# Attention inside a fused 8-core block: the maxima as eight block-diagonal operand rows written by VectorE, the mask folded into the reciprocals

**Profiler page.** One profiled execution on the slowest core, in us unless ns is written; L12 is line 12 of the kernel. 1 busy time (PEld: TensorE's weight loads), 2 busy tenths in 40 slices (PEclk: granted clock), 3 DMA queues, 4 the chain that ended last, 5 costly groups with the idle time before them and its releaser, 6 DMA issues. The chain is left out here.

```text
span 455.7 us, 5226 instructions; the slowest of 8 cores (436.4 to 455.7 us)
## 1 busy us (share of the span) xinstructions
PE 376.6 (83%) x1692; PEld 269.5 (59%) x1692; DVE 283.4 (62%) x464; ACT 176.2 (39%) x318; POOL 171.2 (38%) x158
## 2 busy tenths in 40 slices
PE   1595795969899999999984889996876969759797
PEld 1484684848788888888864644542343423248585
DVE  3585999977536372715383796772744642686862
ACT  2253202135324422323032296772544636624370
POOL 5476586419103121203026270084142340423922
PEclk9997987889999999999997798997988879858999
DMA  5999864304953635202025537673536341071331
GB/s 138 196 185 326 200 146 133 139 1 135 349 139 103 208 93 200 69 1 70 23 101 127 142 116 205 171 192 93 143 93 151 77 115 60 13 276 38 148 124 61
DMA packets 25863, 60.36 MB, mean 132 GB/s; under 512 B 4702, under 2 KB 4958, under 8 KB 25064
## 3 DMA queue, kind: packets, MB, share of 16 engines
q1 hardware_dynamic: 23815, 54.77, 42.4%
q10 hardware_dynamic: 2021, 5.25, 4.1%
HBM read 50.69 MB, written 9.08 MB: 131 GB/s over the span
## 5 line engine op out<-in xcount | busy, mean ns | idle before, releaser
L1399 DVE TENSOR_REDUCE att_nmax<-att_psS 128x1 f32<-128x512 f32 x128 | 80.6, 683 | 46.4 <-PE att_psS L1344 46.3
L1277 ACT ACTIVATE att_pt<-att_psB 128x512 f32<-128x512 f32 x128 | 70.1, 601 | 57.9 <-PE att_psB L1355 48.5
L1355 PE MATMUL att_psB<-att_qk 128*128 128x512 f32 x128 | 57.5, 456 | 19.6 <-DMA att_qk<-att_mrow 18.7
L391 PE MATMUL mix_psY<-mix_kv,mix_skew 128*128 128x288 f32 (+3 forms) x256 | 52.9, 371 | 16.4 <-DMA mix_skew<-taps_pad 10.0
L1344 PE MATMUL att_psS<-att_qk 128*128 128x512 f32 x128 | 61.4, 481 | 6.1 <-DMA att_qk<-att_lay 5.7
L391 PEld LDWEIGHTS mix_psY<-mix_kv,mix_skew 128*128 128x128 f32 x256 | 46.9, 221 | 22.6 <-issue 14.1
L681 POOL TENSOR_TENSOR moe_hid<-moe_hid,cwb 128x512 f32<-128x512 f32 x12 | 19.0, 1589 | 82.4 <-DVE moe_hid L908 61.8
L1344 PEld LDWEIGHTS att_psS<-att_qk 128*128 128x128 f32 x128 | 27.3, 215 | 38.3 <-issue 14.3
L1355 PEld LDWEIGHTS att_psB<-att_qk 128*128 128x128 f32 x128 | 26.8, 212 | 34.8 <-DMA att_qk<-att_mrow 21.1
L908 DVE TENSOR_TENSOR moe_hid<-moe_psU,moe_act_g 128x512 f32<-128x512 f32 x15 | 10.3, 689 | 50.5 <-issue 31.3
L1297 PE MATMUL att_psO<-att_pt,att_va 128*32 128x512 f32 x224 | 33.2, 670 | 0.7 <-ACT att_pt L1277 0.5
(11 more groups left out here) (276 smaller groups left out, 839.7 us busy)
## 6 DMA issues: line engine op xcount, KB each, us to landing
mix_skew<-taps_pad SPq DMA_DIRECT2D x32, 256.0 KB, 5.1
att_qk<-att_lay SPq DMA_DIRECT2D x15, 416.0 KB
gu_raw<-in_moe_gu SPq DMA_DIRECT2D x4, 1536.0 KB, 7.5
ffn_gu_raw<-in_ffn_gu SPq DMA_DIRECT2D x16, 256.0 KB, 3.5
ffn_gu_raw<-in_ffn_gu SPq DMA_DIRECT2D x8, 512.0 KB, 5.9
moe_dn_raw<-in_moe_dn SPq DMA_DIRECT2D x5, 768.0 KB, 4.7
cwb<-cw_rows SPq DMA_DIRECT2D x12, 256.0 KB
att_lay<-moe_k_hi SPq DMA_DIRECT2D x8, 256.0 KB, 7.3
```

What stands on the lines that cost most here:

```text
L391: mm = pe.matmul(psY[h % 4][:, lag * PAIRS:LB * PAIRS], skew[:, h % SKEWS, lag * P:(lag + 1) * P], kv[:, g % 2, h % QUAD, 0:LB - lag, :].r ...
L1277: act.activation(pt[:, e % PTS, k, j, :], psB[(8 * e + i) % 3][:], ACT.Exp).then_inc(exp_ok, 1)
L1355: pe.matmul(psB[n % 3][:], qk[:, e % SLOTS, 1, j, cols], qk[:, e % SLOTS, 0, j, :], start=True, stop=True).then_inc(b_ok, 1)
L1399: dve.tensor_reduce(nmax[:, u % 2, j, k:k + 1], psS[n % 3][:], AX.X, ALU.max, negate=True).then_inc(max_ok, 1)
```

**Timings so far.**

| | us |
|---|---|
| time, median of 3 runs | 458.35 (455.26 to 459.42) |
| span of the profiled execution, slowest of 8 cores | 455.7 |
| spans of the 8 cores | 436.4 to 455.7 |
| PE busy | 376.6 (83%) |
| VectorE (DVE) busy | 283.4 (62%) |
| ScalarE (ACT) busy | 176.2 (39%) |
| GpSimd (POOL) busy | 171.2 (38%) |

**Reference program.**

```python
x = x + tanh(g_xattn[0]) * _L0_xattn_ref(ctx, ctx, _layernorm(x), ssm_kernel, D, 8)   # "mix"
x = x + tanh(g_ffn[0]) * _L0_ffn_ref(_layernorm(x), ...)                             # "moe"
x = x + tanh(g_xattn[1]) * _L1_xattn_ref(_layernorm(x), ctx, mask, mask, ...)        # "att"
x = x + tanh(g_ffn[1]) * _L1_ffn_ref(_layernorm(x), gate_up_proj, down_proj)         # "ffn"

def _L1_xattn_ref(target, source, target_mask, source_mask, Wq, bq, Wk, bk, Wv, bv):
    q, k, v = ...                       # projections, (b, 16 heads, 16, 512)
    dot = einsum('bhdt,bhds->bhts', q, k) / sqrt(HEAD_DIM)
    mask = target_mask[:, :, :, None] * source_mask[:, :, None, :]
    dot = mask * dot - (1.0 - mask) * NEG
    amap = softmax(dot, axis=-1) * mask
    return einsum('bhts,bhds->bhdt', amap, v)
```

**Modification.** The operand tile gets eight rows for maxima, at its lowest partitions, instead of one row behind the others: row (j, k) holds the maxima of head j in the columns of block k and zeros elsewhere, and the other operand has ones in all eight rows. VectorE writes them all with one product of the turned maxima in PSUM, repeated, and a corner of the identity, repeated; ScalarE's copy and the DMA go. The operand fill moves 60 rows instead of 52. The mask is multiplied into the reciprocals of the denominators (128x16) by VectorE and no longer into the outputs (128x512) by GpSimd; the outputs keep four buffers and are divided in place. The steps of the outputs of the first five groups are each placed later, and GpSimd's work is put in another order.

```diff
@@ -44,8 +44,10 @@
 GROUPS = BC * AH // GH
 UNITS = BC * AH // 2
 NEG = 1.0e6
-HI, MASK, MAX = 0, 3 * HD, 3 * HD + 3
-QROWS = MAX + 1
+MAX, MAXROWS = 0, 8
+HI = MAX + MAXROWS
+MASK = HI + 3 * HD
+QROWS = MASK + 4
 FOLD = 16
 
 
...
@@ -638,7 +640,9 @@
                 if u == 1:
                     for b in range(BC):
                         for side in range(2):
-                            sp.dma_start(lay[b, side, MASK:MASK + 4], mrows[b, side].unsqueeze(1).broadcast_to((4, AH, L))).then_inc(s["mlay_out"], 16)
+                            sp.dma_start(lay[b, side, MASK:QROWS], mrows[b, side].unsqueeze(1).broadcast_to((4, AH, L))).then_inc(s["mlay_out"], 16)
+                            sp.dma_start(lay[b, side, MAX:MAX + MAXROWS], bass.AP(tensor=mrows.tensor, offset=((b * 2 + side) * 4 + 3) * L,
+                                                                                 ap=[[0, MAXROWS], [0, AH], [1, L]])).then_inc(s["mlay_out"], 16)
...
@@ -1008,7 +1012,7 @@
         for e in range(2):
             for n, shape in (("gu", [P, LB, 2 * FI]), ("dn", [P, LB, L])):
                 raw_then_low(nc, both, f, n, e, shape)
-        osb = keep("att_osb", [P, 2, L]); yo = keep("att_yo", [P, 2, L]); rec = keep("att_rec", [P, L])
+        osb = keep("att_osb", [P, OUTS, L]); rec = keep("att_rec", [P, L])
...
             bv = sb("bv", [P, C]); mcg = sb("mcg", [P, BC, LB])
-            nmax = sb("nmax", [P, 2, 2, LB]); mrow = sb("mrow", [2 * LB, 2, P], F32R)
-            den = sb("den", [P, FOLD]); rden = sb("rden", [P, FOLD])
-            rec_rows = nc.dram_tensor("att_rec_rows", (GH, L), F32, kind="Internal").ap()
+            nmax = sb("nmax", [P, 2, MAXROWS])
+            den = sb("den", [P, FOLD]); rden = sb("rden", [P, FOLD]); mden = sb("mden", [P, BC, FOLD])
+            rec_rows = nc.dram_tensor("att_rec_rows", (2, GH, L), F32, kind="Internal").ap()
...
-
-            eng.wait_ge(mcopy_ok, u + 1)
-            eng.dma_start(qk[MAX:MAX + 1, u % SLOTS, 0].bitcast(F32), mrow[:, u % 2, :].bitcast(F32)).then_inc(max_in[u % 2], 16)
-
         @block.sync
         def _(sp):
             sp.dma_start(bv[:], d["b_v"].broadcast_to((P, C))).then_inc(bv_in, 16)
             sp.dma_start(mcol[:], d["mask_t"]).then_inc(mc_in, 16)
-            sp.wait_ge(s["mlay_out"], 16 * 2 * BC)
+            for b in range(BC):
+                sp.dma_start(mden[:, b, :], bass.AP(tensor=d["mask"].tensor, offset=b * L, ap=[[0, GH], [FOLD, L // FOLD], [1, FOLD]])).then_inc(md_in, 16)
+            sp.wait_ge(s["mlay_out"], 16 * 2 * 2 * BC)
             for u in range(SLOTS):
                 sp.wait_ge(zeros_ok[u], 2)
                 fill(sp, u)
...
-                sp.dma_start(den[:], osb[HD:P:2 * HD, g % 2, :]).then_inc(den_in, 16)
+                sp.dma_start(den[:], osb[HD:P:2 * HD, g % OUTS, :]).then_inc(den_in, 16)
 
             def factors(g):
 
                 sp.wait_ge(rden_ok, g + 1)
-                if g > 0:
-                    sp.wait_ge(rec_in, 16 * g)
-                sp.dma_start(rec_rows.rearrange("h (q c) -> (h q) c", c=FOLD), rden[:]).then_inc(rden_out, 16)
+                if g > 1:
+                    sp.wait_ge(rec_in, 16 * (g - 1))
+                sp.dma_start(rec_rows[g % 2].rearrange("h (q c) -> (h q) c", c=FOLD), rden[:]).then_inc(rden_out, 16)
 
             def repeated(g):
                 sp.wait_ge(rden_out, 16 * (g + 1))
                 if g > 0:
                     sp.wait_ge(y_ok, g)
-                sp.dma_start(rec[:], bass.AP(tensor=rec_rows.tensor, offset=0, ap=[[L, GH], [0, 2 * HD], [1, L]])).then_inc(rec_in, 16)
+                sp.dma_start(rec[:], bass.AP(tensor=rec_rows.tensor, offset=g % 2 * GH * L, ap=[[L, GH], [0, 2 * HD], [1, L]])).then_inc(rec_in, 16)
 
             def store(g):
 
                 sp.wait_ge(y_ok, g + 1)
                 for h in range(GH):
                     p0 = (g * GH + h) * HD // FE
-                    sp.dma_start(f["xa"][p0:p0 + HD // FE], yo[2 * HD * h:2 * HD * h + HD, g % 2, :]).then_inc(y_out[g % 2], 16)
+                    sp.dma_start(f["xa"][p0:p0 + HD // FE], osb[2 * HD * h:2 * HD * h + HD, g % OUTS, :]).then_inc(y_out[g], 16)
 
             for b in range(BC):
                 sp.wait_ge(s["rows2_out"][b], 16 * KC)
             n = 0
             for e in range(UNITS):
                 for i in (0, 4):
-                    if i == 4 and FIRST_MAXIMA <= e + 1 < UNITS:
-                        maxima_in(sp, e + 1)
                     if i == 4 and e == 1:
                         spill_second(1)
                     if i == 0 and 1 < e < UNITS - SLOTS + 1:
@@ -1140,14 +1139,16 @@
                         sp.wait_ge(b_ok, 8 * e + i + 1)
                         load(n)
                         n += 1
-                    if i == 0 and e % 2 == 0 and 3 <= e // 2 < BY_DMA + 3:
-                        repeated(e // 2 - 3)
+                    if i == 0 and e % 2 == 0 and 4 <= e // 2 < BY_DMA + 4:
+                        repeated(e // 2 - 4)
                 if e % 2 == 0 and 2 <= e // 2 < BY_DMA + 2:
                     denominators(e // 2 - 2)
-                if e % 2 == 1 and 2 <= e // 2 < BY_DMA + 2:
-                    factors(e // 2 - 2)
-                if e % 2 == 1 and 3 <= e // 2 < BY_DMA + 3:
-                    store(e // 2 - 3)
+                if e % 2 == 0 and 3 <= e // 2 < BY_DMA + 3:
+                    factors(e // 2 - 3)
+                if e % 2 == 1 and 4 <= e // 2 < BY_DMA + 4:
+                    store(e // 2 - 4)
+            repeated(BY_DMA - 1)
+            store(BY_DMA - 1)
             ffn["sync"](sp)
 
         @block.gpsimd
...
-            pool.memset(va[:, :, :, :, HD:], 1.0).then_inc(ones_ok, 1)
-            pool.memset(yT[:, 0], 0.0).then_inc(yT0_ok, 1)
-            pool.memset(yT[:, 1:, 0:BY_DMA % TURNED], 0.0).then_inc(yT0_ok, 1)
-
-            def masked(g):
+
+            def outputs(g):
 
                 pool.wait_ge(osb_ok, g + 1)
-                if g >= 2:
-                    pool.wait_ge(y_out[g % 2], 16 * GH * (g // 2))
-                pool.tensor_tensor(yo[:, g % 2, :], osb[:, g % 2, :], mbc[:, g * GH // AH, :], ALU.mult).then_inc(ym_ok, 1)
-
-            def outputs(g):
-
-                pool.wait_ge(ym_ok, g + 1)
                 pool.wait_ge(rec_in, 16 * (g + 1))
-                pool.tensor_tensor(yo[:, g % 2, :], yo[:, g % 2, :], rec[:], ALU.mult).then_inc(y_ok, 1)
...
-                if g + 1 < LB:
-                    split("gu", g + 1)
-                elif g + 1 < LB + 2:
-                    split("dn", 2 * (g + 1 - LB))
-                    split("dn", 2 * (g + 1 - LB) + 1)
-            outputs(BY_DMA - 1)
+            pool.wait_ge(bv_in, 16)
+            biased(0)
+            queries(0)
+            pool.memset(va[:, :, :, :, HD:], 1.0).then_inc(ones_ok, 1)
+            queries(1)
+            queries_low(0)
+            biased(1)
+            queries_low(1)
+            for u in range(2, UNITS):
+                if u == 2:
+                    pool.memset(yT[:, 0], 0.0).then_inc(yT0_ok, 1)
+                    pool.memset(yT[:, 1:, 0:BY_DMA % TURNED], 0.0).then_inc(yT0_ok, 1)
+                if u >= 10 and u % 2 == 0:
+                    outputs((u - 10) // 2)
+                if 8 <= u < 8 + LB:
+                    split("gu", u - 8)
+                if 12 <= u < 12 + LB:
+                    split("dn", u - 12)
+            for g in range((UNITS - 10) // 2, BY_DMA):
+                outputs(g)
             ffn["gpsimd"](pool)
...
-            def maxima(u):
-                act.wait_ge(mt_ok, u + 1)
-                if u >= 2:
-                    act.wait_ge(max_in[u % 2], 16 * (u // 2))
-                act.activation(mrow[:, u % 2, :], psM[0:2 * LB, 0:P], ACT.Copy).then_inc(mcopy_ok, 1)
-                if u < FIRST_MAXIMA:
-                    maxima_in(act, u)
-
             def output(g):
                 act.wait_ge(av_ok, LB * (g + 1))
-                if 2 <= g < BY_DMA + 2:
-                    act.wait_ge(ym_ok, g - 1)
-                    act.wait_ge(den_in, 16 * (g - 1))
-                if g >= BY_DMA + 2:
-                    act.wait_ge(oT_ok, g - BY_DMA - 1)
-                act.activation(osb[:, g % 2, :], psOut(g)[:], ACT.Copy).then_inc(osb_ok, 1)
+                if g >= OUTS:
+                    act.wait_ge(y_out[g - OUTS], 16 * GH)
+                act.activation(osb[:, g % OUTS, :], psOut(g)[:], ACT.Copy).then_inc(osb_ok, 1)
 
...
-                    if i == 3 and u <= UNITS:
-                        maxima(u - 1)
                     if i == 1 and e % 2 == 0 and e >= 4:
...
             def turn_maxima(u):
                 pe.wait_ge(max_ok, 8 * (u + 1))
                 if u > 0:
-                    pe.wait_ge(mcopy_ok, u)
-                pe.transpose(psM[0:2 * LB, 0:P], nmax[:, u % 2].rearrange("p j k -> p (j k)"), ident[:]).then_inc(mt_ok, 1)
+                    pe.wait_ge(diag_ok, u)
```

(64 more changed lines are left out.)

**Outcome.** Run time went down by 3.1%.

On the chip of the first comparison the kernel took 445.35 us (444.11 to 446.34, 4 runs) against 458.88 us for the kernel before: ratio 0.9691, interval 0.9623 to 0.9758. The change makes the kernel faster on both, by 13.5 and by 6.0 us (the second under 2%), where 21 us had been forecast. Times are medians of all runs, while ratios and intervals leave out executions in a slower state that this chip has, so a ratio can differ a little from the quotient of two times.

The account below looks back on a forecast made before the run. The prediction took VectorE to bound the attention loop after the change, at about 101 us against 127. Its sum was 458.4 - 27 + 5 = 436 us; it predicted 437 us, range 427 to 449.

Parts of the forecast that it names:

- The forecast's sum: Whole kernel: 458.4 us less 27 us in the attention loop plus 5 us for waits that stay, giving 436 us.
- the forecast's strongest case against the change: Fills 3 us late in some 10 units, end waits 4 us for last group's rows: 465 us; slower, chance 0.03.
- The cost of the product and the new bound: Attention loop: VectorE's new product takes about 1.24 us, 20 us over 16 units; VectorE then bounds the loop at about 101 us.
- The ceiling of 27 us: Attention loop: most the change can gain, VectorE's 127 us (80.6 busy, 46.4 idle) falling to about 101 us.
- 37.3 us of idle matmuls: Second scores in the attention loop: matmuls on the operand tile sat idle 37.3 us for the maxima row's DMA.
- The last group's output in time: End of the attention: last group's output by DMA comes one step later but arrives before the loop's last units end.
- 5 us for fills that come later: Operand fills in the attention loop: 60 rows instead of 52, less time each in shorter units; 5 us of waits stay.
- Off the path: Mask in the attention's reciprocals: takes five GpSimd products off, adds five tiny ones, off the path; no gain counted.
- tiny: Attention's reciprocals: the five added products with the mask are tiny and off the path; no time given.

**Why the prediction was right in direction and range, and the gain a third smaller than forecast.**

The forecast was 437 us in a range of 427 to 449, faster by over 1% with a chance of 0.93. Measured were 445.35 us: faster, inside the range, with a gain of 13.5 us where 21 had been expected.

**Main cause.** The attention computes its scores twice, and the second scores need a row of maxima. PE no longer waits for that row to come by DMA, since VectorE writes the maxima itself. Its matmuls stood still for that row for 16.5 us in the median core (18.7 on the profiled, slowest one) and for none after, and the stretch from the first score matmul to the last second-score matmul (the loop) became 16.2 us shorter, 134.7 to 118.5 us. VectorE became the bound: in the loop it was busy for 86.1 us and idle for 48.7 before, busy for 105.0 and idle for 13.7 after, and with its new product of 8 x 1024 written twice the loop went from 117.4 to 134.6 us and the time from 444.8 to 460.8 us. On the second chip the moved output steps alone left 8.4 us of PE's wait for the row, and the block-diagonal rows took it away.

**The forecast's sum, against the slowest cores: the loop right in size, two terms left out.** The sum was 27 us off the loop and 5 us back. Slowest core before against slowest core after, the loop is 23.4 us shorter, close to those 22. But the attention started 6.2 us later, the stretch behind the loop is 3.1 us longer and the rest 0.8, which leaves 13.3 us. The sum had nothing for the start and nothing for the stretch behind; 4 us for late rows at the end stood only in the forecast's strongest case against the change.

**The cost of the product and the new bound: right.** The step put 20 us into VectorE, from products that took 414 ns for 256 elements and 689 ns for 512. It measured 19.2 us, 1201 ns each. The same two rows leave 414 - (689 - 414) = 139 ns that don't grow with the size. The Trainium skill ("Perfetto Trace Analysis", section "Optimizing Scalar/DVE Operations") gives about 125 ns as the fixed overhead of a VectorE operation on PSUM in busy time, and about twice that in profiled latency; the rows here are near the first and do not show the doubling.

**The ceiling of 27 us: read from one core.** It came from core 3, whose loop was the longest of the eight (143.7 us, median 134.7), and on that core the loop fell by 26.1 us, to 117.6. In the median core it fell by 16.2. That the profiled slowest core was one with a long loop is partly luck for the forecast. After the change the slowest cores are so by their late start: with loops of 117.6 to 120.3 us on all cores, the three whose attention started at 257.5 to 258.1 us are the three slowest.

**37.3 us of idle matmuls: misread.** The forecast set this sum against its ceiling as what the row costs. It adds weight loads and matmuls that wait in the same places; the matmuls alone waited 18.7 us over the whole span. The forecast did not build on it, so its sum is untouched.

**The last group's output in time: wrong.** The forecast said that the later output steps would have the last rows there before the loop's last units end. The chain showed three rounds of repeated reciprocals (7.96, 4.83 and 4.75 us), product and stores one behind the other, then 4.92 us of additions on GpSimd. With the last two of these groups left out, the stretch behind the loop fell from 15.7 to 9.0 us and the time from 444.8 to 435.9 us. The step had no sum behind it. The repeated reciprocals of all groups go into one tile, so each group must be multiplied before the next can arrive, and in SyncE's queue the four stores of a group, 0.6 to 0.7 us each, stand ahead of the next transfer.

**5 us for fills that come later: wrong in kind.** The fills, 15% larger, held matmuls and weight loads for 8.8 us in the median core, against 9.9 before. The waits that stay are others: in the loop VectorE was still idle for 13.7 us, 9.9 of them for first scores, where the forecast had it without idle time but for those 5 us.

**"Off the path": what was missed.** The forecast called the mask in the reciprocals off the path and gave the moved output steps no gain. They are no smaller a part than the rows. With the block-diagonal rows alone the kernel took 448.0 us against 451.4, since VectorE then waited 7.6 to 11.0 us for the DMA of the denominators, which its reciprocals need, with the reductions standing behind them. That wait had been hidden behind the wait for the maxima: it was 1.2 us on the profiled core before. With the output steps alone, and the maxima still sent by DMA, it took 445.8 us. With both, but the steps in their old places, it took 449.8 us, no different from before (ratio 0.9993), with a loop of 131.2 us for 117.4. The later places take the wait for the denominators (7.0 us of the 13.8 in this last run) off VectorE's path, and that costs the 5 us behind the loop.

**The eight rows ahead of the attention: put at nothing.** The forecast counted the rows in the fills and not the 1 MB by which they are first written to DRAM, in four writes that SyncE's queue issues from 148 us on, in the MoE part, ahead of further weights of that part. On core 1 of the second chip a weight load was issued at 171.6 us with them and at 159.9 without, PE stood still for 3.0 us, and then its granted clock was 0.50 (1.2 of 2.4 GHz) from 195 to 198 us, where it was 1.00 without them. The third quarter of that part's 596 matmuls took PE 34.2 us on all 16 cores of the two profiled kernels that don't write the rows; on the slowest core of each of the five kernels of the second chip that write them it took 38.2 to 40.8 us, with 2.2 to 3.7 us of idle time before one matmul and behind it the granted clock at 0.50 for 3 to 7 us. Their slowest cores start the attention at 255.6 to 259.6 us, against 250.8 and 251.7 us for those of the two kernels without the writes. The medians hide this (249.8 to 251.4 us on the second chip), as only some cores are held. No run moves the writes, so what they cost in time is not isolated.

In the first trace all cores started late, the median by 6.7 us. Two stretches of core 3 of the kernel after (stretch, us; busy us of PE, PEld, DVE, ACT, POOL; granted clock, DMA share, GB/s) show a slower TensorE:

```profile
120.00:130.00 10.00, 10.00 (x41) 8.28 (x40) 1.54 (x3) 3.61 (x5) 0.00 (x0) 0.86 0.65 227
...
180.00:190.00 10.00, 10.00 (x41) 8.33 (x40) 0.79 (x2) 1.74 (x2) 1.28 (x1) 0.86 0.53 167
```

The granted clock was 0.86 in 110 to 130 us and in 180 to 200 us, between its two levels (1.00 is 2.4 GHz, half of it 1.2 GHz), with PE busy for 9.2 to 10 of each 10 us and no fall of its work ahead of it. Before, it was 1.00 from 100 us on until the part ended. The first dip comes ahead of the new writes, and PE stood still for 0.9 us at most in the place where it did on the second chip. So that trace's late start is in part of another kind, and why its clock fell stays open.

**Also open:** why the change gains 13.5 us on one chip and 6.0 on the other. The kernel before took 458.9 us on the first and 450.8 us on the second, where it was not profiled; the kernel after is nearly the same on both (445.4 and 444.8 us). A shorter wait for the maxima on the second chip would fit, but no trace shows it. The range of the time holds on both chips, the forecast gain on neither, and on the second it is less than a third of what was forecast.

**The rows beside the output steps.** On the second chip the whole change is only 1.0 us below the output steps alone (444.8 and 445.8 us, ratios to before 0.9881 and 0.9908 with overlapping intervals), though its loop is 6.9 us shorter in the median core (117.4 for 124.3). The late start takes most of that: the profiled slowest core starts the attention at 257.0 us with the rows and at 250.8 without them.

**What to carry to other kernels.**

When a wait is taken off the path, look for the next wait in the same order of the same engine: here the denominators' DMA cost VectorE 1.2 us while PE was held up by another transfer, and 7.6 to 11.0 us once it was not. Steps placed later to hide a transfer have to be followed to their last round: sum the whole serial chain of the last groups against what is left of the loop, not one transfer. Count the transfers that a change adds ahead of its own stage as well: here 1 MB written 100 us earlier held back other weights on some cores. And take the ceiling of a gain, and its parts after, from several cores: the slowest one before may be so by the very stretch that the change mends, and a median hides a delay that only some cores have.

**What the hardware showed that I had not expected.**

A tiny VectorE product can take as long as a GpSimd instruction. The product of the mask and the reciprocals, 128x16 from two SBUF tiles, took 0.17 to 0.18 us in four of five cases, with no GpSimd instruction running, and 2.37 us in the fifth. The timeline of the kernel after (start us, us, engine, line, instruction) has a GpSimd subtraction that starts 0.04 us earlier and ends with it:

```profile
336.79 2.38 POOL L1188 TENSOR_TENSOR ffn_gu_lo<-ffn_gu_raw,ffn_gu_hi 128x1024 fp32r<-128x1024 f32 x1
336.83 2.37 DVE L1376 TENSOR_TENSOR att_rden<-att_rden,att_mden 128x16 f32<-128x16 f32 x1
```

With the output steps one step earlier it met GpSimd's work more often and took 0.36, 0.81, 1.26 and 2.13 us in four of five cases. The Trainium skill ("SBUF — State Buffer", section "SBUF: two separate sides") says that a VectorE operation with two SBUF inputs and a GpSimd operation that reads SBUF use a shared port pair, which the one that starts first holds for its whole instruction; by that rule, the traces agree: each of the slow products ended within 0.05 us of a GpSimd instruction that had started ahead of it. The forecast had called these products tiny. They are, until they meet GpSimd.

Small transfers took long on the path beside larger ones: the maxima row of 4 KB 7.79 to 8.17 us before, right behind 256 KB of repeated reciprocals, the denominators' 8 KB 5.28 us with the output steps one step earlier. No run measured either of them on an empty queue.
